# Normalisations run inside two mixture-of-experts stages, with their weights fetched in earlier stages

**Profiler page.** The page is one execution under the profiler, slowest core; times in us unless marked ns, Lnnn a source line. Parts: engine busy times, 40 slices in busy tenths (PEclk is TensorE's granted clock), DMA queues, the critical chain, the costliest instruction groups (busy, mean ns, idle before and its releaser), DMA issues. The chain is left out here.

```text
span 2842.2 us, 78133 instructions
## 1 busy us (share of the span) xinstructions
PE 2343.0 (82%) x33552; PEld 1578.0 (56%) x33552; DVE 1695.6 (60%) x3920; ACT 1050.9 (37%) x1914; POOL 1095.0 (39%) x979
## 2 busy tenths in 40 slices
PE   2899999999999999999992999993666666686487
PEld 1566666666666666666661556661455555433365
DVE  2676766767667676676663454546744541386576
ACT  3343433433434334343332222223323221464454
POOL 2245454554445544455454000004743640385100
PEclk9999999999999999999995999996766655798799
DMA  3000000000000000000001000000000000100001
GB/s 136 2 1 2 2 2 2 2 2 1 2 2 2 2 1 2 2 1 2 2 1 45 1 1 0 0 1 4 3 4 4 4 4 4 67 1 0 18 0 30
DMA packets 13804, 25.63 MB, mean 9 GB/s; under 512 B 2096, under 2 KB 10800, under 8 KB 12720
## 3 DMA queue, kind: packets, MB, share of 16 engines
q1 hardware_dynamic: 13488, 20.93, 2.1%
HBM read 18.83 MB, written 2.10 MB: 7 GB/s over the span
## 5 line engine op out<-in xcount | busy, mean ns | idle before, releaser
L709 DVE TENSOR_TENSOR enc_sm<-enc_b_sc,enc_cm 128x2048 f32<-128x2048 f32 x192 | 440.0, 2292 | 273.3 <-PE enc_b_sc L389 272.9
L963 PEld LDWEIGHTS moe_b_y<-moe_down,moe_hid 128*128 128x128 f32 x1600 | 205.1, 193 | 98.0 <-issue 66.8
L404 PE MATMUL enc_b_o<-enc_sm,enc_vx 128*32 128x128 f32 x6144 | 225.2, 275 | 19.4 <-DVE enc_sm L709 19.4
L619 ACT ACTIVATE enc_hid<-enc_b_b,wts_cols 128x512 f32<-128x512 f32 x192 | 132.0, 688 | 293.1 <-PE enc_b_b L519 293.1
L963 PE MATMUL moe_b_y<-moe_down,moe_hid 128*128 128x128 f32 x1600 | 213.4, 278 | 25.8 <-DVE moe_acc L1095 24.5
L404 PEld LDWEIGHTS enc_b_o<-enc_sm,enc_vx 128*32 128x32 f32 x6144 | 159.5, 109 | 109.3 <-issue 107.6
L389 PE MATMUL enc_b_sc<-enc_qx,enc_kf 32*128 32x256 f32 x3072 | 220.0, 400 | 0.0
L530 PE MATMUL enc_b_a<-wts_mats,enc_hid 128*128 128x128 f32 x1536 | 213.1, 282 | 0.0
L954 PE MATMUL moe_b_v<-moe_xT,moe_up 128*128 128x512 f32 x400 | 206.7, 602 | 5.1 <-ACT moe_hid L1008 5.1
L530 PEld LDWEIGHTS enc_b_a<-wts_mats,enc_hid 128*128 128x128 f32 x1536 | 187.6, 192 | 41.3 <-issue 25.9
L519 PE MATMUL enc_b_b<-enc_h1T,wts_mats 128*128 128x512 f32 x384 | 206.2, 619 | 3.0 <-ACT enc_h1T L658 1.6
(11 more groups left out here) (314 smaller groups left out, 5222.5 us busy)
## 6 DMA issues: line engine op xcount, KB each, us to landing
wts_mats<-in_enc_mats SPq DMA_DIRECT2D x6, 768.0 KB, 11.0
fir_tz<-in_dlt_long SPq DMA_DIRECT2D x4, 1024.0 KB, 8.0
wts_rows<-in_enc_rows SPq DMA_DIRECT2D x6, 448.0 KB, 11.6
top_resid<-in_x SPq DMA_DIRECT2D x8, 256.0 KB, 4.9
moe_up<-in_moe_up SPq DMA_DIRECT2D x1, 2048.0 KB, 7.7
out_y<-out_row SPq DMA_DIRECT2D x8, 256.0 KB, 3.5
moe_down<-in_moe_down SPq DMA_DIRECT2D x1, 1024.0 KB, 9.7
moe_up<-in_moe_up SPq DMA_DIRECT2D x1, 576.0 KB, 4.2
```

The lines of the kernel that those rows point to most:

```text
L404: ins = pe.matmul(where[r], vx[:, b, t, 8 * f + 2 * r + par, :], sm[:, t % 2, r, 2 * f + par, :], start=(f == 0 and par == 0), stop=(par = ...
L619: act.activation(hid[:, f, :], b_b[:, :], ACT.Relu, bias=cols[:, layer(it), K_BF1 + f:K_BF1 + f + 1]).then_inc(hid_ready, 1)
L709: dve.tensor_tensor(sm[:, t % 2, :, :, :], b_sc[:, :, :].rearrange("p r (j i) -> p r j i", j=4), cm[:, :].unsqueeze(1).unsqueeze(1).to_bro ...
L963: last = pe.matmul(b_y[e % 2][:, t * D:(t + 1) * D], hid[:, u % 3, t * P:(t + 1) * P], down[:, e, f, :], start=(f == 0 and t == 0), stop=( ...
```

**Old kernel.**

| | us |
| --- | --- |
| Median of 3 runs (lowest, highest) | 2836.45 (2835.1, 2838.34) |
| The profiled execution, its span | 2843.94, 2842.2 |
| Last sum of the encoder (GpSimd) starts | 1519.9 |
| Normalisation n1, first instruction | 1522.8 |
| Last instruction of moe0 (a copy on GpSimd) starts | 1928.8 |
| First copy out of the gate stage, last one (ScalarE) | 2525.6, 2631.2 |
| Normalisation n3, first instruction | 2632.7 |
| Last copy of moe1 (GpSimd) starts | 2830.7 |
| First sum of the store stage starts | 2832.1 |
| Busy share of PE, DVE, ACT, POOL | 82%, 60%, 37%, 39% |

**Reference program.**

```python
h = x
h = h + encoder(layernorm(h))        # 6 layers, linear attention, 16 heads
h = h + moe0(layernorm(h))           # 8 experts, F = 256, top 2, gated
h = h + delta_mixer(layernorm(h))    # delta rule, short and long FIR, gate, out projection
h = h + moe1(layernorm(h))           # 8 routed experts and a shared one, H = 128, top 2

def layernorm(x): return (x - mean(x)) / sqrt(var(x) + 1e-5)     # no affine part
def moe0(x):      # silu(x Wg) * (x Wu), then W2, weighted by the softmax of the two best logits
def moe1(x):      # relu(x W1) ** 2, then W2, weighted by the normalised sigmoids of the two best
```

**Modification.** The three normalisation stages n1, n2 and n3 and the store stage go away (n0 stays). Each `mixture` adds the block's rows to `resid` on GpSimd and normalises group g+1 while it works on group g; moe0 also adds its own result and normalises it for the mixer behind it (`back`), group by group and one group late. moe1 adds its result to `resid` on GpSimd into a row buffer of two, and stores each group as it is complete. Both mixtures are unrolled into one sequence of `8 * U` units, with a double `acc`. The experts of moe0 are loaded into the room of the encoder's first four layers once those are done; the mixer's weights are loaded behind the encoder's; the weights of the gate and of moe1 behind the long filter's. The mixer's beta weights come narrow and are broadcast on GpSimd, and VectorE's masks are built after its first iteration.

```diff
             weights.fetch(sp, a)
+            mixer.fetch(sp, a)
...
+    def fetch_experts(self, sp, a):
+        up, down = self.experts()
+        sp.dma_start(up, a["moe0_up"]).then_inc(self.experts_in, 16)
+        sp.dma_start(down, a["moe0_down"]).then_inc(self.experts_in, 16)
...
+class MixerWeights:
...
+    def fetch(self, sp, a):
+        for dst, src in ((self.wqkv[:, :, :], a["dlt_wqkv"]), (self.bw[:, :], a["dlt_bw"]),
+                         (self.taps[:, :, :], a["dlt_taps"]), (self.ftaps[:, :], a["dlt_short"])):
+            sp.dma_start(dst, src).then_inc(self.loaded, 16)
...
+class LateWeights:
...
+    def fetch(self, sp, a):
...
+        sp.dma_start(self.up[:, :, :, :, :], a["moe1_up"]).then_inc(self.experts_in, 16)
+        sp.dma_start(self.down[:, :, :, :], a["moe1_down"]).then_inc(self.experts_in, 16)
+        sp.wait_ge(self.gate_in, 112)
+        sp.wait_ge(self.experts_in, 32)
...
+        @block.sync
+        def _(sp):
+            sp.wait_ge(x_ready, 4 * ngroups)
+            w.fetch_experts(sp, a)
+            sp.wait_ge(w.experts_in, 32)
...
+class Norm:
+
+    def __init__(self, s, tag, resid, normed):
+        self.resid, self.normed = resid, normed
...
+    def add(self, pool, g, update):
+        pool.tensor_tensor(self.resid[:, self.tiles(g), :], self.resid[:, self.tiles(g), :], update, ALU.add
+                           ).then_inc(self.summed, 1)
+
+    def moments(self, dve, g):
+        dve.wait_ge(self.summed, g + 1)
+        if g:
+            dve.wait_ge(self.stats, 2 * TILES * g)
+        for t in range(TILES):
+            dve.bn_stats(self.st6[:, t, :], self.resid[:, g * TILES + t, :]).then_inc(self.stats, 1)
+
+    def variance(self, dve, g):
+        dve.wait_ge(self.stats, 2 * TILES * g + TILES)
+        if g >= 2:
+            dve.wait_ge(self.applied, TILES * (g - 1))
+        for t in range(TILES):
+            dve.bn_aggr(self.mv[:, g % 2, t, :], self.st6[:, t, :]).then_inc(self.stats, 1)
+        dve.wait_ge(self.stats, 2 * TILES * (g + 1))
+        dve.tensor_scalar(self.veps[:, g % 2, :], self.mv[:, g % 2, :, 1], 1e-5, None, ALU.add).then_inc(self.var_ready, 1)
+
+    def power(self, pool, g, mhalf):
+        pool.wait_ge(self.var_ready, g + 1)
+        pool.tensor_tensor(self.rstd[:, g % 2, :], self.veps[:, g % 2, :], mhalf, ALU.pow).then_inc(self.rstd_ready, 1)
+
+    def shifts(self, dve, g):
+        dve.wait_ge(self.rstd_ready, g + 1)
+        dve.scalar_tensor_tensor(out=self.shift[:, g % 2, :], in0=self.mv[:, g % 2, :, 0], scalar=-1.0,
+                                 in1=self.rstd[:, g % 2, :], op0=ALU.mult, op1=ALU.mult).then_inc(self.shift_ready, 1)
+
+    def apply(self, act, g):
+        act.wait_ge(self.shift_ready, g + 1)
+        for t in range(TILES):
+            act.activation(self.normed[:, g * TILES + t, :], self.resid[:, g * TILES + t, :], ACT.Identity,
+                           scale=self.rstd[:, g % 2, t:t + 1], bias=self.shift[:, g % 2, t:t + 1]).then_inc(self.applied, 1)
...
-    TURN, ROUTE, CHOOSE, MARK, WEIGH = (3, 5, U - 3, U - 2, U) if gated else (2, 3, 4, 7, U)
+    U = experts * blocks
+    NU = ngroups * U
+    if gated:
+        MOMENTS, VARIANCE, SHIFTS, APPLY, TURN, ROUTE, CHOOSE, MARK, WEIGH = 1, 2, 4, 5, 7, 9, 10, 11, 12
+    else:
+        MOMENTS, VARIANCE, SHIFTS, APPLY, TURN, ROUTE, CHOOSE, MARK, WEIGH = 0, 1, 2, 3, 4, 5, 6, 7, 8
+
+    def unit(n):
+        return n // U, (n % U) // blocks, n % blocks if gated else 0
...
+            if not gated:
+                for g in range(ngroups):
+                    sp.wait_ge(row_ready, g + 1)
+                    sp.dma_start(out_dram[g * G:(g + 1) * G, :].rearrange("(t p) c -> p t c", p=P), row[:, g % 2, :, :]
+                                 ).then_inc(row_out[g % 2], 16)
+                for b in range(2):
+                    sp.wait_ge(row_out[b], 8 * ngroups)
...
+            def total_of(g):
+                pool.wait_ge(acc_step, TILES * experts * (g + 1))
+                if gated:
+                    back.add(pool, g, acc[:, g % 2, :, :])
+                else:
+                    if g >= 2:
+                        pool.wait_ge(row_out[g % 2], 16 * (g // 2))
+                    pool.tensor_tensor(row[:, g % 2, :, :], resid[:, g * TILES:(g + 1) * TILES, :], acc[:, g % 2, :, :],
+                                       ALU.add).then_inc(row_ready, 1)
+
+            front.add(pool, 0, x[:, 0:TILES, :])
+            pool.memset(mhalf[:, :], -0.5).then_inc(const_ready, 1)
             for e in range(NE):
                 pool.memset(index[:, e:e + 1], float(e)).then_inc(const_ready, 1)
             pool.memset(rw[:, :, :, :], 1.0).then_inc(const_ready, 1)
-
-            def fetch(g):
-                pool.tensor_copy(xg[:, :].rearrange("p (t c) -> p t c", t=TILES),
-                                 x[:, bass.ds(g * TILES, TILES), :]).then_inc(xg_ready, 1)
-
-            def store(g):
-                pool.wait_ge(acc_ready, g + 1)
-                pool.tensor_copy(x[:, bass.ds(g * TILES, TILES), :], acc[:, :, :]).then_inc(stored, 1)
-
-            pool.sem_inc(stored, 1)
-            fetch(0)
-            pool.wait_ge(xt_done, 1)
-            fetch(1)
-            with pool.Fori(0, ngroups - 2) as g:
-                pool.wait_ge(xt_done, g + 2)
-                fetch(g + 2)
-                store(g)
-            store(ngroups - 2)
-            store(ngroups - 1)
+            pool.wait_ge(const_ready, 1)
+            front.power(pool, 0, mhalf[:, :])
+            for g in range(ngroups):
+                if g + 1 < ngroups:
+                    front.add(pool, g + 1, x[:, (g + 1) * TILES:(g + 2) * TILES, :])
+                    front.power(pool, g + 1, mhalf[:, :])
+                if g:
+                    total_of(g - 1)
+                    if gated:
+                        back.power(pool, g - 1, mhalf[:, :])
+            total_of(ngroups - 1)
+            if gated:
+                back.power(pool, ngroups - 1, mhalf[:, :])
...
+            turn(0)
+            pe.wait_ge(weights_in, 32)
+            for n in range(NU + 2):
+                g, u = n // U, n % U
+                if n < NU:
+                    expand(n)
+                    if n == 0:
+                        pe.wait_ge(loaded, 16 * NLOAD)
+                        logits(0)
+                    if g + 1 < ngroups and u == TURN:
                         turn(g + 1)
-                    if u == ROUTE and not last:
-                        logits(g + 1, 1 - b)
-                    if u >= 2:
-                        contract(g, u - 2)
-
-            pe.wait_ge(loaded, 16 * NLOAD)
-            turn(0)
-            logits(0, 0)
-            group(0, 0)
-            with pe.Fori(0, ngroups // 2 - 1) as i:
-                group(2 * i + 1, 1)
-                group(2 * i + 2, 0)
-            group(ngroups - 1, 1, last=True)
+                    if g + 1 < ngroups and u == ROUTE:
+                        logits(g + 1)
+                if n >= 2:
+                    contract(n - 2)
...
+            front.apply(act_e, 0)
+            copy_x(0)
+            for n in range(NU):
+                g, u = n // U, n % U
+                hidden(n)
+                if n == 1:
+                    scores(0)
+                if g + 1 < ngroups:
+                    if u == APPLY:
+                        front.apply(act_e, g + 1)
+                    if u == TURN:
+                        copy_x(g + 1)
+                    if u == MARK:
+                        scores(g + 1)
+                if gated and g and u == 9:
+                    back.apply(act_e, g - 1)
+            if gated:
+                back.apply(act_e, ngroups - 1)
...
+            front.moments(dve, 0)
+            front.variance(dve, 0)
+            front.shifts(dve, 0)
+            dve.wait_ge(const_ready, NE + 2)
             dve.wait_ge(loaded, 16 * NLOAD)
-            choose(0)
-            mark(0)
-            weigh(0, 0)
-            group(0, 0)
-            with dve.Fori(0, ngroups // 2 - 1) as i:
-                group(2 * i + 1, 1)
-                group(2 * i + 2, 0)
-            group(ngroups - 1, 1, last=True)
-
+            for n in range(NU + 3):
+                g, u = n // U, n % U
+                if n < NU:
+                    if gated:
+                        product(n)
+                    if n == 0:
+                        choose(0)
+                    if n == 1:
+                        mark(0)
+                    if n == 2:
+                        weigh(0)
+                    if g + 1 < ngroups:
+                        if u == MOMENTS:
+                            front.moments(dve, g + 1)
+                        if u == VARIANCE:
+                            front.variance(dve, g + 1)
+                        if u == SHIFTS:
+                            front.shifts(dve, g + 1)
+                        if u == CHOOSE:
+                            choose(g + 1)
+                        if u == MARK:
```

(110 more changed lines are left out.)

182 lines of the change are left out of this document (81 added, 101 removed).

**Estimate beforehand.** TensorE was taken to bound the mixtures, and chains in which it stands still the joints. Savings 28 + 19 + 23 + 5.5 + 9 + 5, less 1 for unrolled code and early loads, made 88.5: 2748 us, range 2727 to 2768.

**After the run.** Run time went down by 3.3%.

| | before | after |
| --- | --- | --- |
| Median (lowest, highest), us | 2837.39 (2835.1, 2839.25), 4 runs | 2744.48 (2741.36, 2746.77), 4 runs |
| Profiled execution, its span | 2843.94, 2842.2 | 2741.36, 2739.7 |
| Ratio to before | | 0.9672, 95% interval 0.9655 to 0.9689 |

The kernel became 92.9 us faster by the medians. The table cuts both spans at the same places; its lines add up to 102.5. They hold for this pair of executions, and a stretch can differ between executions by more than a small entry of the table (the encoder's last sum, for instance, starts between 1519.6 and 1526.7 us in the traces of the changed kernel and its variants).

What follows compares the result with a forecast made beforehand.

Steps and rivals of the forecast that it cites:

- The joint in front of moe0: From the start of n1 to moe0's first product: 17 us for 45, saving 28, with only group 0 left in the chain.
- the 4 us of routing: In front of moe0: routing that still delays the first products, 4 of the 17 us estimated to remain.
- The gap before the mixer: TensorE's gap between moe0 and the mixer: falls from 31.3 to about 12 us, saving 19.
- The 9.7 us that the count took over: In the old gap before the mixer: the first group is normalised 9.7 us after TensorE stopped.
- The joint in front of moe1: From n3 to moe1's first gather, 42.6 us: start after about 8 + 3 + 8, whole routing included, saving 23.
- The end: From the last copy's start to the span's end: 11.5 us become one sum and one 256 KB store, about 6, saving 5.5.
- Inside moe0: Neighbouring groups' units run on into each other, at most 14 us back; in-order normalisations stall TensorE at times; 9 taken.
- at most 1.7 us per group: Inside moe0: the most that units of neighbouring groups running on into each other can give back, 14 us in all.
- Inside moe1: 1.6 us more VectorE work per group and a turn close behind the scaling eat most of the gain, leaving 5 us.
- a turn that follows the scaling by one unit only: Inside moe1: with 1.6 us more per group, said to eat most of the gain, leaving 5 us.
- The mixer: In the mixer: masks behind the first iteration and the broadcast change nearly nothing.

**Why the prediction was right, and which steps were off.**

The forecast was 2748 us, range 2727 to 2768; 2744.48 was measured. The main cause of the 92.9 us was named: at the joints between stages TensorE had stood still while eight groups were normalised, and now waits for one. For two of the three joints that is shown by putting the two normalisations in front of the mixtures back as stages: the first product of moe0 came 17.9 us later and TensorE's gap before moe1 was 26.6 us instead of 8.4, and the kernel ran at 0.9762 of the kernel before instead of 0.9672, some 25 us slower (36 us lost at the joints, 10 won back inside moe1). The third joint, in front of the mixer (22.7 us), is read from the traces alone. In front of moe0 the rest is 11 us of waiting for the experts, whose load no longer stands behind a normalisation stage, and about 4 us of routing that had run ahead of the first product.

- **The joint in front of moe0: forecast a saving of 28 us, measured 32.8 (48.3 to 15.5 us from the encoder's last sum to the first product).** The mechanism was right: eight groups of normalisation and then 3 MB of experts had stood in front of the first product. The normalisation stage held 17.9 of the 32.8 us, as the run with it put back shows. The chain of one group was put at 8 us and took 7.0; the turn, expansion and activation at 5 and took 6.4; the 4 us of routing mostly fell behind the first product, which the count had put in front of it. By the third product 30 us are left. Of the rest of the 32.8 us, 11 were the wait for the experts. That they are fetched inside the encoder matters little: fetched at the start of moe0 they made TensorE wait 2.8 us and the first product come 2.1 us later.
- **The gap before the mixer: forecast 31.3 to 12, measured 8.6 us.** Saving 22.7 instead of 19. In the kernel before that gap ended with the load of the mixer's weights, 3.1 us after the start of the mixer's stage. The 9.7 us that the count took over from the old stage included VectorE's moments of the second group, which stood ahead of the first one's shift.
- **The joint in front of moe1: forecast 23, measured 23.1 us.** The end: forecast 5.5, measured 6.4 us, as one sum and one store of 256 KB follow the last gather. The store landed in a median of 2.3 us, where the eight of the old last stage took 3.5. The Trainium skill (DMA: Bandwidth & Descriptors, Anatomy of one DMA) gives about 2.0 us fixed and bytes over 436 GB/s for a DMA through GpSimd's path; as an estimate that is 2.6 us for 256 KB, and the 2.3 us measured on SyncE's queue are a little below it.
- **Inside moe0: forecast 9, measured 17.4 us. This is the step that failed.** The prediction read "at most 1.7 us per group" out of TensorE's idle share and then took a third off for stalls by the normalisations' in-order steps. Both parts were wrong. There were no stalls: TensorE was busy for 296.00 of 296 us with two normalisations per group inside. And the old group lost more than its idle time, 2.2 us (17.4 over eight groups). Two things made up the loss. The first is the train of units that ran empty at the end of each group (the last two units contracted before the next group begins): drained again in the changed kernel, with its routing late, the stretch took 348.9 us, 5.2 more than with a continuous train, and TensorE waited for VectorE's sums only 0.9 us of that. The second is VectorE's routing chain, which the kernel before lengthened by a separate semaphore increment after each link (3.3 us for its first part against 2.3): with the increments back on top of the drained train the stretch took 355.6 us, 14.1 more than the 341.5 of the change at the same granted clock (1.00), and TensorE's old wait of about 1.7 us per group for the sums was back (11.8 us in total). The prediction counted the first and did not mention the second. 3.3 us to the old 358.9 stayed unexplained. The late place of the routing alone cost nothing with a continuous train and the short chain; the long chain with a continuous train was not run.
- **Inside moe1: forecast 5, measured 6.7 us, as a difference of two larger terms.** The step "a turn that follows the scaling by one unit only" was right. TensorE waited 1.9 us at the first turn inside and 1.1 us at each later one for ScalarE, which scales four tiles (1.65 us) between two units; with no normalisation inside, a group took 18.0 us instead of 19.4 and the stretch of contractions 140.8 instead of 150.8. So the normalisation inside moe1 costs 10 us. The other side, 20.4 us per group before against 18.0 without it, is larger. The waits of TensorE show where it lay: 11.8 us for VectorE's sums and 6.4 us for ScalarE's hidden tiles in the kernel before, 1.0 us for the sums in the run without normalisation inside. Whether the continuous train or the shorter chain took them away was not tested in moe1. The Trainium skill (PSUM — Partial Sum Buffer, Engine vs sequencer instructions) calls ScalarE's, VectorE's and GpSimd's queues strict FIFO; the trace agrees: the four scalings take 1.65 us from 2585.99, and the next unit's activation, behind them in the program, starts at 2587.55, when the last of them ends.
- **The mixer: forecast "nearly nothing", measured 6.6 us longer in the pair of profiles.** Moving the masks behind the first iteration does delay GpSimd's first power, by 4.1 us, as the run with the masks in front again shows (24.5 to 20.4 us after the first transpose). The forecast missed that. But the stage's length with one and the same mixer code ranged from 466.8 to 479.9 us over the runs, so that the cost in time isn't settled. The run showed one thing more: counted from GpSimd's first memset of the stage the power starts after 20.6 us in the kernel before and after 20.6 us with early weights and the masks in front. So the load of the mixer's weights, for which the first transposes had waited 3.1 us, did not delay the power, and some 3 of the 6.6 us may be only the earlier start of the count. That is an estimate from these starts.

The total came out 3.5 us off, which is closer than the terms were, and in part luck: the terms that were too small (moe0's inside by 8, the joints by 9, the others by 4) stood against a mixer that was 6.6 us longer and a difference of the medians that is 9.6 us smaller than that of the two profiled spans. That the change would be faster, and by the joints, was no luck: they gave 85.0 of the 102.5 us, with the end of the kernel.

**What to carry to other kernels.**

Price a stage between two pipelines by the neighbours' gap and not by its busy time: only one group's chain has to stay in the gap, and here it measured 7 us against 24 for eight. Then look for what stands behind it, such as a load that the next stage issues only at its start. When work is put into an in-order pipeline, count the units between a step and its user: with two and more (moe0) it was free, with one (moe1) it took 1.4 us of 19.4 per group. And before changing where a slow step stands, look at whether the pipeline runs empty just behind it; with the train kept going, and the shorter chain, the place of the routing did not matter. And an idle share need not bound what a rearrangement gives back: here 1.7 us of it stood for a gain of 2.2 us per group.

**What the runs showed of the hardware.**

- A separate semaphore increment after each link of VectorE's chain costs about 0.11 us (an estimate, 1.00 us over nine links): the nine links of the routing's first part took 3.32 us with it and 2.32 without, on the same data.
- The 3 MB of experts, issued at 1526.66 in the run that fetched them at moe0's start, let TensorE go on at 1537.19: 10.5 us, of which group 0's sum, scaling and turn hid all but 2.8.
- The mixer, 467 to 480 us of small matmuls with gaps that no wait explains (its issue gaps on PE add up to 119 to 128 us in every run), varied by 13 us between the profiled executions of kernels whose mixer code is the same. The stretch of moe0 with one and the same code varied by 2.4 us (341.5 to 343.9), with the time at which the clock rose (1.00 granted in its first 11 us at the one end, 0.79 at the other).
